# Decoder layer: prologue work moved between engines, a bfloat16 flag broadcast, and softmax denominators by a shuffle

### Which function is being tuned?

```python
def _L0_attn_ref(x, w_qkv, w_out, b_out):          # one head of 64, causal
    q, k, v = jnp.split(jnp.einsum('bnd,ed->bne', x, w_qkv), 3, axis=-1)
    sim = jnp.einsum('bid,bjd->bij', q, k) * scale
    sim = jnp.where(causal[None], sim, -jnp.finfo(sim.dtype).max)
    out = jnp.einsum('bij,bjd->bid', jax.nn.softmax(sim, axis=-1), v)
    return jnp.einsum('bnd,od->bno', out, w_out) + b_out

def _L0_xattn_ref(query, key, value, mask, Wq, bq, Wk, bk, Wv, bv, Wo, bo):   # 16 heads of 8
    scores = jnp.einsum('bhqd,bhkd->bhqk', Q, K) / np.sqrt(D_K)
    scores = jnp.where(m == 0, NEG, scores)
    x = jnp.einsum('bhqk,bhkd->bhqd', jax.nn.softmax(scores, axis=-1), V)
    return x.transpose(0, 2, 1, 3).reshape(b, -1, D_MODEL) @ Wo.T + bo

def _L0_ffn_ref(x, W_fc, ln_w, ln_b, W_proj):      # absmean: weights to -1, 0, 1
    h = jax.nn.gelu(jnp.einsum('btd,hd->bth', x, absmean(W_fc)), approximate=False)
    return jnp.einsum('bth,dh->btd', layernorm(h, ln_w, ln_b), absmean(W_proj))

x = x + _L0_attn_ref(_layernorm(x), ...)
x = x + _L0_xattn_ref(_layernorm(x), ctx_1024, ctx_1024, mask, ...)
x = x + _L0_ffn_ref(_layernorm(x), ...)
```

### What was edited?

In the prologue, six of the eight normalizations of a quad of tokens go from VectorE to GpSimd, in a list that GpSimd works through with its bias additions, and so does the making of the ternary weights. The copy of the transposed probabilities goes from VectorE to ScalarE. The absolute sums of the weights and their product are made in the prologue instead of in the third step. The flag broadcast takes bfloat16 operands over all 128 rows instead of float32 ones over 57. The product with `sel_den` is replaced by a shuffle on VectorE within each group of 32 partitions, and the constants that it needed are left out.

```diff
+        SUM_OF = [GR + DK * ((p // DK) % 2) for p in range(32)]
@@ GpSimd
+            def normed(n, u):
+                for k in range(QUAD):
+                    g = QUAD * n + k
+                    last = nc.gpsimd.tensor_scalar(xn[u][:, k, :], xs[:, g, :], mean[:, g:g + 1], rstd[:, g:g + 1],
+                                                   ALU.subtract, ALU.mult)
+                last.then_inc(xn_ready, 1)
+
+            def ternary(n):
+                w = (wfc_n[:, :, :].rearrange("p c d -> p (c d)"), wpr_n[:, :])[n]
+                pool.wait_ge(tern_ev, 1)
+                nc.gpsimd.tensor_scalar(tmp_t[:, :], w, gam[:, 2 + n:3 + n], None, ALU.is_lt)
+                nc.gpsimd.tensor_scalar(tern[:, n, :], w, gam[:, n:n + 1], None, ALU.is_gt).then_inc(tern_c, 1)
...
+            for q in range(2):
+                bias_of(0, q)
+            pool.wait_ge(dev_ready, 1)
+            pool.wait_ge(p1_tr, 2)
+            for u in range(2):
+                normed(2 + u, u)
+            for q in range(2, NQ):
+                bias_of(0, q)
+            for n in range(2):
+                ternary(n)
+            pool.wait_ge(dev_ready, 2)
+            pool.wait_ge(p1_tr, 4)
+            for u in range(2):
+                normed(u, u)
...
+            pool.wait_ge(dev_ready, 3)
+            pool.wait_ge(xn_tr, NQ + 2)
+            for u in range(2):
+                normed(2 + u, u)
@@ ScalarE, each half of the first attention
+                for u in range(2):
+                    act.wait_ge(p1_tr, 2 * half + u + 1)
+                    nc.scalar.copy(p1T[u], bank1[u][1][0:TOK, 0:QT].rearrange("p (k j) -> p k j", k=QUAD)
+                                   ).then_inc(p1T_ready, 1)
                 if half == 1:
                     std(3, 0, NP // 2)
@@ TensorE
+                if half == 0:
+                    pe.wait_ge(pool_c, N_CONST)
+                    pe.wait_ge(tern_ready, 1)
+                    nc.tensor.matmul(bank1[0][2][:, 0:2], ones[:, :], wsum[:, 0:2], start=True, stop=True
+                                     ).then_inc(tern_tr, 1)
...
-            def denominators(s):
-                pe.wait_ge(raw_ready, s.b)
...
-                nc.tensor.matmul(psM[:, 0:GQ], sel_den[:, 0, :], own[:, :, :].rearrange("p a q -> p (a q)"),
-                                 start=True, stop=True).then_inc(den_done, 1)
...
-                        nc.tensor.matmul(psM[:, 0:S], ones[CROW:ROWS, :], some_d[CROW:ROWS, :], start=True, stop=True).then_inc(some_bc, 1)
+                        nc.tensor.matmul(psM[:, 0:S], ones_b[:, :], some_d[:, :], start=True, stop=True).then_inc(some_bc, 1)
@@ VectorE
                 for u in range(2):
                     dve.wait_ge(p1_ready, 2 * half + u + 1)
-                    nc.vector.reciprocal(rec1[:, u, :], sum1[:, u, :])
-                    dve.wait_ge(p1_tr, 2 * half + u + 1)
-                    nc.vector.tensor_copy(p1T[u], bank1[u][1][0:TOK, 0:QT].rearrange("p (k j) -> p k j", k=QUAD)
-                                          ).then_inc(p1T_ready, 1)
+                    nc.vector.reciprocal(rec1[:, u, :], sum1[:, u, :]).then_inc(rec1_ready, 1)
...
-                for u in range(2):
-                    normed(2 * (1 - half) + u, u, xn_ready)
...
             def divided(s):
-                dve.wait_ge(den_done, s.b)
-                nc.vector.reciprocal(rec[:, :, :].rearrange("p a q -> p (a q)"), psM[:, 0:GQ]).then_inc(rec_c, 1)
-                dve.wait_ge(rec_c, 2 * s.b)
+                dve.wait_ge(raw_ready, s.b)
+                dve.sem_inc(own_open, 1)
+                nc.vector.stream_shuffle(den[:, :, :].rearrange("p a q -> p (a q)"),
+                                         own[:, :, :].rearrange("p a q -> p (a q)"), SUM_OF).then_inc(rec_c, 1)
+                dve.wait_ge(rec_c, 3 * s.b - 1)
+                nc.vector.reciprocal(rec[:, :, :].rearrange("p a q -> p (a q)"), den[:, :, :].rearrange("p a q -> p (a q)")
+                                     ).then_inc(rec_c, 1)
+                dve.wait_ge(rec_c, 3 * s.b)
...
-                    if s is steps[2] and t == 0:
-                        weight_sums()
-                    if s is steps[2] and t == 1:
-                        weight_gammas()
                     if s is steps[2] and t == 2:
                         largest_queries(1)
-                        ternary(0)
```

More of the change, by code:

```diff
@@ L118, in decoder_layer @@
         col_f = sb("col_f", [128, 128])
[L119 to L122, removed]
         late_col = sb("late_col", [128, 128])
@@ L126, in decoder_layer @@
         head_of = sb("head_of", [128, 2])
-        den_row = sb("den_row", [128, 2])
-        sel_den = sb("sel_den", [128, 2, 128])
         bv_w = sb("bv_w", [D, 2, TOK])
@@ L186, in decoder_layer @@
         some = sb("some", [128, 1])
-        some_d = sb("some_d", [128, S])
+        some_d = sb("some_d", [128, S], BF16)
+        ones_b = sb("ones_b", [128, 128], BF16)
         qz = sb("qz", [D, S])
@@ L201, in decoder_layer @@
         own = sb("own", [D, 2, S])
+        den = sb("den", [D, 2, S])
         rec = sb("rec", [D, 2, S])
@@ L243, in decoder_layer @@
             sem("ident_ready"), sem("w_ready"), sem("w_tr"), sem("w_ev"), sem("wx_ev"))
-        tern_ready, tern_tr, tern_ev = sem("tern_ready"), sem("tern_tr"), sem("tern_ev")
+        tern_ready, tern_tr, tern_ev, tern_c = sem("tern_ready"), sem("tern_tr"), sem("tern_ev"), sem("tern_c")
         bias_added = sem("bias_added")
@@ L252, in decoder_layer @@
         y1_done, x2_ready = sem("y1_done"), sem("x2_ready")
+        rec1_ready, dev_ready = sem("rec1_ready"), sem("dev_ready")
         bv_ready, bv_done, bo_ready = sem("bv_ready"), sem("bv_done"), sem("bo_ready")
@@ L272, in decoder_layer @@
         sc_done, exp_done, pv_done = sem("sc_done"), sem("exp_done"), sem("pv_done")
-        raw_ready, den_done, o_ready = sem("raw_ready"), sem("den_done"), sem("o_ready")
+        raw_ready, o_ready = sem("raw_ready"), sem("o_ready")
+        own_open = sem("own_open")
         y2_done, x3_ready = sem("y2_done"), sem("x3_ready")
@@ L294, in keys_of @@
             return stack[0:ROWS, u, g * S2 + t * KP:g * S2 + t * KP + 128]
-        N_W1, N_W, N_B, N_POOL = 3, 6, 10, 10
+        N_W1, N_W, N_B, N_POOL = 3, 6, 10, 12
         N_EARLY, N_CONST = 5, 7
@@ L438, in _ @@
                 lambda: nc.gpsimd.memset(mask_in[CROW:CROW + 1, :], 0),
+                lambda: nc.gpsimd.memset(some_d[:, :], 0.0),
+                lambda: nc.gpsimd.memset(ones_b[:, :], 1.0),
             )):
@@ L446, in _, with bias_of @@
             pool.wait_ge(b_ld, 16 * N_B)
[L447 to L457, removed]
+            def bias_of(a, q):
+                n = NQ * a + q
+                pool.wait_ge(xn_ready, n + 1)
+                if n:
+                    pool.wait_ge(bias_added, n)
+                four = xs[:, QUAD * q:QUAD * (q + 1), :]
+                bias = (bout_r, bo_r)[a]
+                nc.gpsimd.tensor_tensor(four, four, bias[:, :].rearrange("p (o d) -> p o d", o=1).broadcast_to(
+                    [TOK, QUAD, D]), ALU.add).then_inc(bias_added, 1)
@@ new lines, in normed @@
+            def normed(n, u):
[9 more added lines that the diff above has]
+                nc.gpsimd.tensor_scalar(tern[:, n, :], w, gam[:, n:n + 1], None, ALU.is_gt).then_inc(tern_c, 1)
+                pool.wait_ge(tern_c, 2 * n + 1)
+                nc.gpsimd.tensor_tensor(tern[:, n, :], tern[:, n, :], tmp_t[:, :], ALU.subtract).then_inc(tern_c, 1)
+                pool.wait_ge(tern_c, 2 * n + 2)
+                pool.sem_inc(tern_ready, 1)
@@ new lines, in _ @@
+            for q in range(2):
[12 more added lines that the diff above has]
+                normed(u, u)
+            pool.wait_ge(bo_ready, 1)
@@ L459, in step @@
+            for q in range(2):
+                bias_of(1, q)
+            pool.wait_ge(dev_ready, 3)
+            pool.wait_ge(xn_tr, NQ + 2)
+            for u in range(2):
+                normed(2 + u, u)
+            for q in range(2, NQ):
+                bias_of(1, q)
             def step(s):
@@ L487, in _ @@
             nc.scalar.copy(woT[:, :, :], psS[:, 3, 0:2 * D].rearrange("p (a d) -> p a d", a=2)).then_inc(wx_ev, 1)
-            act.wait_ge(b_ld, 16 * N_B)
             def queries_half(half):
@@ L497, in queries_half @@
                     n = 2 * half + u
+                    act.wait_ge(b_ld, 16 * N_B)
                     act.wait_ge(qT_done, n + 1)
@@ L659, in _ @@
                     last.then_inc(p1_tr, 1)
+                pe.wait_ge(tern_ev, 1)
                 for u in range(2):
@@ L753, in weigh_two, with project_out @@
                 weigh(s, k, t + 1)
-            def denominators(s):
-                pe.wait_ge(raw_ready, s.b)
-                if s.has(0):
-                    pe.wait_ge(nmax_ready, s.b + 1)
+            def project_out(s):
+                pe.wait_ge(o_ready, s.b)
                 if s.has(1):
                     pe.wait_ge(qe_c, 3 * s.b + 4)
```

(51 more changed lines are left out.)

### Where does the old version spend its time?

The page is one execution under the profiler, slowest core; times in us unless marked ns, Lnnn a source line. Parts: engine busy times, 40 slices in busy tenths (PEclk is TensorE's granted clock), DMA queues, the critical chain, the costliest instruction groups (busy, mean ns, idle before and its releaser), DMA issues.

```text
span 753.7 us, 28515 instructions
## 1 busy us (share of the span) xinstructions
PE 700.8 (93%) x11278; PEld 544.7 (72%) x11279; DVE 551.5 (73%) x1204; ACT 515.7 (68%) x734; POOL 219.4 (29%) x278
## 2 busy tenths in 40 slices
PE   3786789999999999999999999999999999998777
PEld 1563477777777777777777778777777777786456
DVE  6777688877777777777777777777777777763653
ACT  1343457777777777777777777777777777767687
POOL 4111333333333333333333333333333333330000
PEclk9876899999999999999999999999999999999999
DMA  7202887788888888888888888888888888750001
GB/s 153 51 0 75 195 185 170 175 174 191 193 193 196 190 195 191 196 190 193 193 193 192 194 191 195 190 192 186 197 188 194 186 195 196 168 138 9 1 13 37
DMA packets 106725, 119.81 MB, mean 159 GB/s; under 512 B 31264, under 2 KB 84288, under 8 KB 106688
## 3 DMA queue, kind: packets, MB, share of 16 engines
q1 hardware_dynamic: 106688, 119.29, 70.6%
HBM read 90.11 MB, written 29.16 MB: 158 GB/s over the span
## 4 chain that ended last, share of the span: by engine, by line
PE 84%; DVE 6%; ACT 4%; issue 2%; DMA 2%; POOL 1%; SPq 0%; DVEq 0%; ACTq 0%; POOLq 0%
PE psS L818 22%; PE psV L745 22%; PE psA L731 11%; PE psA L717 11%; PE psA L709 6%; PE psM L845 2%; ACT hT L582 2%; PE psM L772 1%; PE psS L885 1%; PE psS L911 1%; PE psM L765 1%; DMA qhl_scratch<-qhl 1%; DMA bo_r<-in_L_xattn_bo_dram 1%; DVE qe L1238 1%; DVE stat L1331 1%
## 5 line engine op out<-in xcount | busy, mean ns | idle before, releaser
L546 ACT ACTIVATE probs<-psS 125x896 f32<-125x896 f32 x384 | 349.1, 920 | 163.3 <-PE psS L818 160.8
L467 POOL COPY stack<-mb 57x750 int32<-57x750 int32 x256 | 202.8, 847 | 396.6 <-DVE mb L1227 371.1
L818 PE MATMUL psS<-qs,stack 121*128 121x112 bf16 x3072 | 212.2, 214 | 5.4 <-ACT probs L546 2.6
L818 PEld LDWEIGHTS psS<-qs,stack 121*128 121x128 bf16 x3072 | 167.5, 98 | 41.3 <-issue 33.1
L745 PE MATMUL psV<-probs,vt 125*32 125x112 f32 x6144 | 188.8, 263 | 1.4 <-issue 1.2
L745 PEld LDWEIGHTS psV<-probs,vt 125*32 125x32 f32 x6144 | 141.7, 110 | 61.5 <-issue 38.5
L731 PE MATMUL psA<-wvT,ctxT 128*125 128x128 f32 x768 | 105.7, 280 | 1.1 <-DVE vt L1279 0.5
L717 PE MATMUL psA<-ctxT,wkT 128*128 128x500 f32 x192 | 102.3, 616 | 3.8 <-DVE khl L1268 3.4
L731 PEld LDWEIGHTS psA<-wvT,ctxT 128*125 128x125 f32 x768 | 91.5, 188 | 2.5 <-DVE khl L1268 1.4
L1215 DVE TENSOR_SCALAR_CACHE_REDUCE m<-mask_in 57x1500 bf16<-57x1500 int32 x32 | 54.8, 1712 | 39.8 <-issue 39.7
L1279 DVE COPY vt<-psA 125x512 f32<-125x512 f32 x96 | 63.2, 685 | 16.4 <-PE psA L731 15.8
(11 more groups left out here) (196 smaller groups left out, 550.1 us busy)
## 6 DMA issues: line engine op xcount, KB each, us to landing
stack<-khl_scratch SPq DMA_DIRECT2D x64, 750.0 KB, 9.7
khl_scratch<-khl SPq DMA_DIRECT2D x32, 750.0 KB, 3.7
cin<-in_ctx_dram SPq DMA_DIRECT2D x32, 672.0 KB
mask_in<-in_mask_BxSxS_ik_dram SPq DMA_DIRECT2D x32, 281.2 KB
qhl_scratch<-qhl SPq DMA_DIRECT2D x32, 112.0 KB, 7.1
qs<-qhl_scratch SPq DMA_DIRECT2D x64, 56.0 KB, 2.0
cin<-in_ctx_dram SPq DMA_DIRECT2D x32, 78.0 KB
mask_in<-in_mask_BxSxS_ik_dram SPq DMA_DIRECT2D x32, 46.9 KB
```

Source lines behind the costliest of these rows:

```text
L467: nc.gpsimd.tensor_copy(stack[CROW:ROWS, s.par(1), g * S2:(g + 1) * S2].bitcast(I32), mb[CROW:ROWS, :].bitcast(I32)).then_inc(rep_done, 1)
L546: nc.scalar.activation(probs[:, t % 4, :].rearrange("p (h n) -> p h n", h=2), psS[0:KP, 2 * (t % 2):2 * (t % 2) + 2, 0:G * GQ // 2], ACT.E ...
L818: last = nc.tensor.matmul(psS[:, 2 * (t % 2) + g // 4, (g % 4) * GQ:(g % 4 + 1) * GQ], keys_of(s.u, g, t), qs[0:ROWS, s.u, g, :], start=Tr ...
```

### How fast was the old version?

| what | value |
|---|---|
| median of 3 runs | 759.08 us (754.92 to 761.5) |
| profiled execution: its time, its span | 755.78 us, 753.7 us |
| busy over the span: TensorE, VectorE, ScalarE, GpSimd | 700.8, 551.5, 515.7, 219.4 us |
| mean granted TensorE clock | 0.973 of full speed |
| stretch 25 to 50 us: TensorE, VectorE, ScalarE, GpSimd; clock | 18.01, 21.95, 10.91, 2.56 us; 0.84 |
| stretch 50 to 75 us | 19.05, 18.66, 8.98, 5.09 us; 0.64 |
| stretch 75 to 110 us | 27.73, 26.72, 17.07, 12.92 us; 0.89 |
| stretch 300 to 450 us | 148.82, 113.79, 111.32, 50.64 us; 1.00 |
| chain that ended last, by engine | TensorE 84%, VectorE 6%, ScalarE 4% |

### Faster or slower?

Change in run time: +1.1%.

The changed kernel takes 769.35 us (median of 4 runs, 766.66 to 770.56), the kernel before 760.29 us (4 runs, 754.92 to 763.2): a ratio of 1.011, with a 95% interval of 1.007 to 1.016. The profiled execution has a span of 768.4 us.

The account below looks back on a forecast made before the run. The prediction took TensorE to set the time in the batch loop. It summed 13.8 us from the loop, 1 us from the prologue and 1 us from the last denominators to about 16 us, from 759 to 743 us, range 737 to 753 us.

Parts of the forecast that it names:

- Two pieces: Batch loop: flag broadcast and denominator product leave TensorE's chain, saving 0.46 us a batch over some 30 batches, 13.8 us.
- the flag's broadcast: Batch loop, TensorE: in bfloat16 one pass instead of two, 0.10 us instead of 0.35 us on the chain, 0.25 us saved.
- the denominators' product: Batch loop, TensorE: the product that holds the chain for 0.21 us goes away, replaced by a VectorE shuffle.
- A shuffle of about 0.2 us: Batch loop, VectorE: it takes on a shuffle of about 0.2 us, in an engine idle a quarter of the time.
- GpSimd's eight normalizations: Prologue: eight normalizations of 128 take GpSimd about 3.6 us against VectorE's 3.10 us, 0.5 us lost at the third use.
- The copy of the probabilities: Prologue: the copy of transposed probabilities no longer waits behind VectorE's constants, about 1 us gained in the first half.
- the table load behind it: Prologue, second half: ScalarE's table load now comes behind its copies, about 0.5 us lost.
- The prologue saves 1 us in all: Prologue: ternary weights' sums and product leaving the chain and the earlier copy, less GpSimd and table-load losses, save 1 us.
- The last denominators: End of the kernel: with the wait for TensorE gone, the last denominators give some 1 us.
- The strongest rival: Batch loop: VectorE's queue and GpSimd delay keys and values 0.5 us a batch; no loop gain, 761 us; within 1%: 0.11.

### Why was the prediction wrong?

It foresaw 743 us and faster, and the kernel became slower, 769.35 us against 760.29 us. The main cause of the measured outcome is no term of the sum: the change moved TensorE's code. In the changed kernel TensorE stood still three times behind the loop, for 9.6 us in all, in the middle of runs of matmuls with nothing to wait for that the profile shows and with an instruction packet within each wait, and it then worked for some microseconds at a lower granted clock (0.72 from 640 to 646 us); the last part took 134.0 us instead of 121.3 us. That it waited for instructions is read from this; that it hangs on where the code stands is shown. The change's executed work, with never-executed instructions added so that each step's code stands where it stood before, took 751.96 us; and the work of the kernel before, with the code moved to where the change had put it, took 773.0 us. The prediction counted what is executed and left out that a shorter list moves all code behind it. The Trainium skill, in "Runtime: NRT & Kernel Launch", section "Instruction fetch mechanics", says that instructions arrive in blocks of 16 KiB, that crossing into the next is mostly hidden, and that a taken branch to a target outside the two blocks at hand makes the engine wait for a fetch. The trace agrees with the size (26 packets on queue 8 make 0.43 MB) and, in the kernel before, with the hiding (no wait above 0.6 us before a matmul with nothing to wait for); the three waits of about 3 us are of the exposed kind, and every step here is entered over a skipped branch. That the branch is what breaks it was not tried. Each of the three waits also fell where other transfers kept the DMA share at 1.00 or more, which is not separated from the rest either.

Point by point:

- Two pieces, the flag's broadcast and the denominators' product, leave TensorE's chain, 0.46 us in every batch, 13.8 us in all. This is the step that failed in the sum. TensorE was indeed spared work, its broadcast now holding the chain 0.05 us and its busy time over 22 batches being 407.6 us instead of 415.5 us, 0.36 us a batch less; but the loop went from 19.00 to 18.92 us a batch, and to 18.89 us with the code where it stood before: with no waits for code about 3 us from the second to the 30th flag (532.1 to 529.2 us). TensorE's being busy 99% of the loop was read as TensorE pacing it. VectorE's sequence from the flag over the queries to the keys' second part was nearly as long, and in one step at 328 us the chain of the kernel before runs through it. Cut TensorE's share of the step and it waits there, 7.6 us in all and up to 0.5 us at a time, instead of 0.9 us in all. With 0.88 us taken out of VectorE's sequence as well (no second, low part of the queries), the loop went to 18.64 us.
- Of the two pieces, the flag was worth about what was said: alone it gave 0.19 us a batch, where 0.25 us was said, and the kernel took 756.05 us. The denominators' product, put at 0.21 us, was worth nothing to the loop, as the whole change has 18.89 us a batch and the flag alone 18.82 us: it stood between the flag and the place where TensorE now waits.
- A shuffle of about 0.2 us on an engine with room: it takes 0.27 us, and without it the loop was no faster (19.01 us a batch). The cost was right. The idle quarter of VectorE says little about room, though: its sequence behind the flag had next to none.
- GpSimd's eight normalizations at 3.6 us, from its addition of 512 elements in 1.30 us; for 8 times 128 elements that rate gives 2.6 us, and the other 1.0 us had no row. They took 6.24 us and 6.23 us at the first two uses, 0.78 us each against VectorE's 0.39 us, and 6.52 us at the third. The Trainium skill, in "GPSIMD Engine Reference", section "Engine selection", puts elementwise work with one tensor input roughly at line rate on GpSimd; this tensor with two scalars per row went at half of VectorE's rate, and the measurement decides. With the normalizations back on VectorE the loop's first flag broadcast was used at 76.84 us instead of 85.37 us; the time was 749.79 us, only 2.2 us less than with them on GpSimd and the code placed alike, and TensorE then waited 3.74 us at the loop's entry with an instruction packet in the wait.
- The copy of the probabilities, about 1 us gained in the first half, and the table load behind it, 0.5 us lost in the second. The output product of the first half began at 31.73 us instead of 35.15 us, 3.4 us earlier; but from 25 to 50 us the granted clock was 0.66 instead of 0.84, and the next half's scores began at 44.02 us instead of 43.89 us. The second half's output product began at 53.63 us instead of 53.60 us, so there neither gain nor loss is left to see.
- The prologue saves 1 us in all. Timed by the first use of each step's flag broadcast, it saved nothing by the second (100.23 us before, 100.24 us after): it was 4.4 us late at the first, and all of it regained before the second, where the weights' sums, their product and VectorE's making of them are gone.
- The last denominators, 1 us: from the 30th flag to the end the change with its code where it stood before took 121.2 us against 121.3 us, so nothing of it shows.
- The strongest rival, VectorE delaying the keys so that the loop wins nothing, was right as to the place and nearly as to the loop's gain, but not as to the reason: it was not VectorE's longer list, as the loop was no faster without the shuffle. It gave the time as 761 us, and what took the time beyond that came with the place of the code. The range, 737 to 753 us, would have held the 751.96 us of the change with its code placed as before, near its upper end, but by luck: the sum was still wrong.

### What carries over to other kernels?

A busy share of 99% and a chain that runs through one engine don't say that shortening its work shortens the loop: look in the same trace for the second sequence that joins each step, and price the saving by the slack that it leaves. This program, with its straight-line code behind a loop, lost 12 to 17 us of 760 us to the mere position of that code, so look for waits inside a run of like matmuls with an instruction packet beside them before a change is judged, and measure the change once with its code moved by never-executed instructions. Work that goes to GpSimd is to be priced by a row of the same kind of operation on it.

### What did the runs show of the hardware?

- Instructions that never execute changed the time by -17.4 us in one kernel and +12 us in the other, with three waits of 2.1 to 3.5 us in the last four batches, one in each of three steps, and some loss at the loop's entry. With as many instruction packets in all (26 on queue 8), one layout hides their fetching and the other does not.
- Such a wait cost more than its length: the step with the 3.28 us wait took 23.7 us from flag to flag (634.38 to 658.11 us) where 19.0 us were taken before, and TensorE's granted clock was 0.72 for the 6 us behind it.
- GpSimd took 0.78 us for a subtraction and multiplication of 112x128 float32 numbers with scalars by row, and 1.30 us for an addition of two tensors of four times the size.
- A float32 broadcast product of 56 columns held the chain 0.35 us, the bfloat16 one 0.05 us; the median of their own records is 0.31 us, two for each product, against 0.19 us, one for each.
